# Second experts' rows weighted on chip and scatter-added in DRAM, first gathers moved into the routes, first low parts moved to VectorE

## What was changed

The second experts' rows are weighted by a per-row factor on ACT, and an indirect DMA with an add puts each 128-row tile on `sums` in DRAM, which the second cross-attention has filled with `X`. Each such DMA waits for the one before it. The two weights and two experts of a token lie behind its row in `tokens1` (rows of 260 values); the route stores them there. The finish is one DMA on SP and one on ACT, from `sums` to the output. Both routes issue the gathers of the first two tiles before their block ends. The low parts of the first expert's weights move from POOL, in the route, to DVE, at the start of the first experts.

```diff
+def gather_first(pool, keep, t):
+    for m in range(SUB0):
+        at = SUB0 * t + m
+        pool.indirect_dma_start(
+            keep.xs0[0:ROWS0, t % 2, m, :], None, keep.tokens0,
+            bass.IndirectOffsetOnAxis(ap=keep.source[0:ROWS0, at:at + 1], axis=0),
+            bounds_check=S * B - 1, oob_is_err=True).then_inc(keep.ld_xs0[t % 2], 16)
+def gather_second(pool, keep, t):
+    pool.indirect_dma_start(
+        keep.xs1[:, t % 2, :], None, keep.tokens1,
+        bass.IndirectOffsetOnAxis(ap=keep.source[:, t:t + 1], axis=0),
+        bounds_check=S * B - 1, oob_is_err=True).then_inc(keep.ld_xs1[t % 2], 16)
...
 (route, POOL)
-            if not second:
-                for k in range(FC):
-                    c = f0_piece(k)
-                    pool.wait_ge(a_hi, k + 1)
-                    pool.tensor_tensor(w_lo[:, 0, c], raw[:, 0, c], w_hi[:, 0, c].bitcast(F32),
-                                       ALU.subtract).then_inc(g_lo, 1)
+            if second:
+                pool.wait_ge(st_tail, 16)
+            pool.wait_ge(d_step, steps["source"])
+            for t in range(2):
+                if second:
+                    gather_second(pool, keep, t)
+                else:
+                    gather_first(pool, keep, t)
...
 (second route, SP)
+                sp.wait_ge(d_step, steps["weights"])
+                    sp.dma_start(keep.tokens1.rearrange("(s b) d -> b s d", b=B)[:, :, D:ROW],
+                                 tail[0:B, :, :]).then_inc(st_tail, 16)
...
 (first experts, DVE, ahead of its loop)
+            for k in range(FC):
+                dve.tensor_tensor(w_lo[:, 0, piece(k)], raw[:, 0, piece(k)], w_hi[:, 0, piece(k)].bitcast(F32),
+                                  ALU.subtract).then_inc(d_w, 1)
...
 (second experts)
-            def store(b):
-                sp.wait_ge(d_y, done(b.s))
-                sp.dma_start(keep.outs1.rearrange("(t r) d -> t r d", r=R)[b.s],
-                             ys[:, b.u, :]).then_inc(st_y[b.u], 16)
+                if t + 2 < TILES1:
+                    pool.wait_ge(s_xT, reuse(t + 2))
+                    pool.wait_ge(d_share, reuse(t + 2))
+                    gather_second(pool, keep, t + 2)
+                pool.wait_ge(a_y, done(t))
+                if t > 0:
+                    pool.wait_ge(st_y[(t - 1) % 2], 16 * ((t - 1) // 2 + 1))
+                    pool.sem_inc(g_y, 1)
                 pool.indirect_dma_start(
+                    keep.sums, bass.IndirectOffsetOnAxis(ap=keep.target[:, t:t + 1], axis=0), ys[:, t % 2, :], None,
+                    bounds_check=keep.sums.shape[0] - 1, oob_is_err=True,
+                    compute_op=ALU.add).then_inc(st_y[t % 2], 16)
+            def out(b):                                  # ACT
+                act.wait_ge(d_y, done(b.s))
+                act.wait_ge(g_y, reuse(b.s))
+                act.activation(ys[:, b.u, :], yb[:, b.u, :], ACT.Identity,
+                               scale=share[:, b.u:b.u + 1]).then_inc(a_y, 1)
+            def share_of(b):                             # DVE
+                dve.wait_ge(ld_x[b.u], b.loaded)
+                dve.wait_ge(a_y, reuse(b.s))
+                dve.scalar_tensor_tensor(out=picked[:, :], in0=xs[:, b.u, D + 2:ROW], scalar=keep.te[:, at],
+                                         in1=xs[:, b.u, D:D + 2], op0=ALU.is_equal, op1=ALU.mult,
+                                         accum_out=share[:, b.u:b.u + 1]).then_inc(d_share, 1)
...
 (second cross-attention, SP)
+            def store_x(b):
+                sp.wait_ge(d_x3, done(b.s))
+                sp.dma_start(keep.sums[0:S * B, :].rearrange("(s b) d -> s b d", b=B)[b.s],
+                             X[0:B, b.s, :]).then_inc(st_x3, 16)
...
 (finish: the gathers, the sums on DVE and the 16 stores are gone)
+            sp.dma_start(out[0:HALF, :], keep.sums[0:HALF, :]).then_inc(stored, 16)
+            act.dma_start(out[HALF:2 * HALF, :], keep.sums[HALF:2 * HALF, :]).then_inc(stored, 16)
```

More of the change, by code:

```diff
@@ L49 @@
 TOPK = 32
+ROW = D + 4
 EPS = 1e-5
@@ L882, in route @@
         diff, ex, den, rden = sb("diff", [P, S, E]), sb("ex", [P, S, E]), sb("den", [P, S]), sb("rden", [P, S])
-        idx = sb("idx", [P, 2, S])
+        tail = sb("tail", [P, S, ROW - D])
+        weights, chosen = tail[:, :, 0:2], tail[:, :, 2:4]
+        lost = sb("lost", [P, TILES1])
+        st_tail = sem("st_tail")
         hot = sb("hot", [P, 2, S, E])
@@ L915, in route @@
             ld_w, folded, a_fold = sem("ld_w"), sem("folded"), sem("fold")
-            ld_f, a_hi, g_lo = [sem("ld_f0"), sem("ld_f1")], sem("f_hi"), sem("f_lo")
-            raw, w_hi, w_lo = keep.f0_raw, keep.f0_hi, keep.f0_lo
+            ld_f, a_hi = [sem("ld_f0"), sem("ld_f1")], sem("f_hi")
+            raw, w_hi = keep.f0_raw, keep.f0_hi
         LG, V8, I8, W2, gath = keep.LG, keep.V8, keep.I8, keep.W2, keep.gath
@@ L965, in _ @@
             link(dve.reciprocal(rden[A], den[A]))
-            link(dve.tensor_tensor(W2[A], ex[A, :, 0:2].rearrange("p s j -> p j s"),
-                                   rden[A].unsqueeze(1).to_broadcast([B, 2, S]), ALU.mult))
+            if second:
+                link(dve.tensor_tensor(weights[A], ex[A, :, 0:2], by8(rden[A], [B, S, 2]), ALU.mult), "weights")
+            else:
+                link(dve.tensor_tensor(W2[A], ex[A, :, 0:2].rearrange("p s j -> p j s"),
+                                       rden[A].unsqueeze(1).to_broadcast([B, 2, S]), ALU.mult))
             dve.wait_ge(s_counts, 1)
             dve.wait_ge(g_ones, 5)
-            link(dve.tensor_copy(run[0][A, PAD:PAD + S, :], ps[A, P:2 * P].rearrange("p (s e) -> p s e", e=E)))
+            link(dve.tensor_copy(run[0][:, PAD:PAD + S, :], ps[:, P:2 * P].rearrange("p (s e) -> p s e", e=E)))
             at, step = 0, 1
             while step < S:
-                link(dve.tensor_tensor(run[1 - at][A, PAD:PAD + S, :], run[at][A, PAD:PAD + S, :],
-                                       run[at][A, PAD - step:PAD + S - step, :], ALU.add))
+                link(dve.tensor_tensor(run[1 - at][:, PAD:PAD + S, :], run[at][:, PAD:PAD + S, :],
+                                       run[at][:, PAD - step:PAD + S - step, :], ALU.add))
                 at, step = 1 - at, 2 * step
@@ L979, in _ @@
             if second:
-                link(dve.tensor_tensor(full[A], by8(run[at][A, PAD + S - 1, :], [B, E, FULL1]),
-                                       keep.view("thresholds")[A].unsqueeze(1).to_broadcast([B, E, FULL1]), ALU.is_gt))
-                link(dve.tensor_reduce(upto[0][A, PADE:PADE + E], full[A], AX.X, ALU.add))
+                link(dve.tensor_tensor(full[:], by8(run[at][:, PAD + S - 1, :], [P, E, FULL1]),
+                                       keep.view("thresholds").unsqueeze(1).to_broadcast([P, E, FULL1]), ALU.is_gt))
+                link(dve.tensor_reduce(upto[0][:, PADE:PADE + E], full[:], AX.X, ALU.add))
                 au, step = 0, 1
                 while step < E:
-                    link(dve.tensor_tensor(upto[1 - au][A, PADE:PADE + E], upto[au][A, PADE:PADE + E],
-                                           upto[au][A, PADE - step:PADE + E - step], ALU.add))
+                    link(dve.tensor_tensor(upto[1 - au][:, PADE:PADE + E], upto[au][:, PADE:PADE + E],
+                                           upto[au][:, PADE - step:PADE + E - step], ALU.add))
                     au, step = 1 - au, 2 * step
-                link(dve.tensor_scalar(base[A], upto[au][A, PADE - 1:PADE + E - 1], float(TILE1), None, ALU.mult))
+                link(dve.tensor_scalar(base[:], upto[au][:, PADE - 1:PADE + E - 1], float(TILE1), None, ALU.mult))
                 link(dve.tensor_tensor(rank[A], rank[A], base[A].unsqueeze(1).to_broadcast([B, S, E]), ALU.add))
[L992 to L996, removed]
+                link(dve.tensor_tensor(below[:], upto[au][:, PADE:PADE + E].unsqueeze(1).to_broadcast([P, TILES1, E]),
+                                       by8(keep.view("fills")[:, 0:TILES1], [P, TILES1, E]), ALU.is_le))
+                link(dve.tensor_reduce(te[:], below[:], AX.X, ALU.add))
             for j in range(2):
@@ L1016, in _ @@
                 link(dve.tensor_tensor(steep[A], steep[A], gone[A], ALU.add))
-                link(dve.scalar_tensor_tensor(out=tile[A], in0=idx[A], scalar=float(SUB0), in1=steep[A],
+                link(dve.scalar_tensor_tensor(out=tile[A], in0=chosen[A].rearrange("p s j -> p j s"), scalar=float(SUB0), in1=steep[A],
                                               op0=ALU.mult, op1=ALU.add))
@@ L1027, in _ @@
             if second:
-                link(dve.tensor_copy(gath[A], slot[A]))
-            else:
-                link(dve.scalar_tensor_tensor(out=slot[A], in0=idx[A], scalar=float(CAP), in1=slot[A],
-                                              op0=ALU.mult, op1=ALU.add))
+                link(dve.tensor_scalar(keep.tile_expert[:], te[:], float(E1 - 1), None, ALU.min))
```

(160 more changed lines are left out.)

16 lines of the change are left out of this document (9 added, 7 removed).

## The computation

```python
# first mixture: 8 experts, capacity 500, gelu, weighted sum scattered back
moe = zeros.at[padded_ids].add(exp_out * padded_probs[:, None])
x = hidden_after_attn + moe
# second mixture: 4 experts, softmax over 4, top two, no capacity
w, i = top_k(softmax(gelu(z @ rW1 + rb1) @ rW2 + rb2), 2)
out = x3 + sum over j of w[:, j] * (gelu(z @ We1[i_j] + be1[i_j]) @ We2[i_j] + be2[i_j])
```

## Where the time went without the edit

| what | us |
|---|---|
| time, median of 3 runs (lowest, highest) | 978.55 (978.18, 979.13) |
| the profiled execution's own time, its span | 978.2, 976.4 |
| PE busy | 763.8 (78%) |
| POOL busy | 407.8 (42%) |
| last logits of the first router written, `source` of the first route written | 283.7, 316.7 |
| first matmul of the first experts | 334.34 |
| second experts, first row transposed to last row written (28 tiles) | 727.8 to 922.8 |
| the finish: first gather, last sum on DVE | 926.4, 973.6 |

### Profiler output for the unedited kernel

One profiled execution on the slowest core, in us unless ns is written; L12 is line 12 of the kernel. 1 busy time (PEld: TensorE's weight loads), 2 busy tenths in 40 slices (PEclk: granted clock), 3 DMA queues, 4 the chain that ended last, 5 costly groups with the idle time before them and its releaser, 6 DMA issues. The chain is left out here.

```text
span 976.4 us, 18187 instructions
## 1 busy us (share of the span) xinstructions
PE 763.8 (78%) x4868; PEld 627.8 (64%) x4869; DVE 563.3 (58%) x1483; ACT 330.6 (34%) x812; POOL 407.8 (42%) x499
## 2 busy tenths in 40 slices
PE   5899996399853399999993688869449999999700
PEld 4688885134542299999993466746428999999600
DVE  0599993396659166766661466723655555555333
ACT  1355552143422144444430233336203333333200
POOL 4244431352534677777531577516211111111076
PEclk9599997555755599999997799978659999999955
DMA  6233320700132524444003456735114443444133
GB/s 190 73 99 100 110 85 9 45 0 1 42 128 102 150 72 147 139 136 138 26 28 101 138 171 202 206 114 210 58 64 119 139 145 120 148 140 125 55 102 101
DMA packets 72147, 104.39 MB, mean 107 GB/s; under 512 B 22989, under 2 KB 56174, under 8 KB 71086
## 3 DMA queue, kind: packets, MB, share of 16 engines
q1 hardware_dynamic: 60954, 87.94, 29.0%
q0 software_dynamic: 9536, 14.38, 6.6%
q10 hardware_dynamic: 1620, 1.64, 0.6%
HBM read 90.38 MB, written 13.50 MB: 106 GB/s over the span
## 5 line engine op out<-in xcount | busy, mean ns | idle before, releaser
L1170 POOL TENSOR_TENSOR f_lo<-f_raw,f_hi 128x512 fp32r<-128x512 f32 x56 | 89.6, 1609 | 39.4 <-ACT f_hi L1196 39.3
L1393 POOL DMA_INDIRECT f_xs<-tokens,source x28 | 28.4, 1014 | 170.0 <-PE f_ps_x L1482 144.7
L1240 DVE CAST f_h_hi<-f_g 128x500 fp32r<-128x500 f32 x64 | 39.3, 614 | 61.4 <-ACT f_g L1212 61.1
L1307 PE MATMUL f_ps_y<-f_lo,f_h_hi 128*125 128x256 f32 x256 | 72.1, 282 | 0.0
L1307 PE MATMUL f_ps_y<-f_hi,f_h_hi 128*125 128x256 f32 x256 | 72.0, 281 | 0.0
L1307 PE MATMUL f_ps_y<-f_hi,f_h_lo 128*125 128x256 f32 x256 | 71.8, 281 | 0.0
L1212 ACT ACTIVATE f_g<-f_ps_h 128x500 f32<-128x500 f32 x64 | 37.6, 589 | 98.3 <-PE f_ps_h L1289 98.2
L1519 PE MATMUL f_ps_y<-w_hi,f_h_hi 128*128 x224 | 65.5, 293 | 1.2 <-DVE f_h_lo L1448 1.2
L1519 PE MATMUL f_ps_y<-w_hi,f_h_lo 128*128 x224 | 63.4, 283 | 0.0
L1519 PE MATMUL f_ps_y<-w_lo,f_h_hi 128*128 x224 | 63.3, 283 | 0.0
L1407 ACT ACTIVATE f_g<-f_u 128x512 f32<-128x512 f32 x56 | 35.4, 632 | 72.8 <-DVE f_u L1432 72.8
(11 more groups left out here) (266 smaller groups left out, 2184.7 us busy)
## 6 DMA issues: line engine op xcount, KB each, us to landing
f_raw<-in_w_f SPq DMA_DIRECT2D x8, 2048.0 KB, 9.4
f_b<-in_be SPq DMA_DIRECT2D x28, 512.0 KB
f_raw<-in_w_f SPq DMA_DIRECT2D x16, 512.0 KB, 5.7
ctxT<-in_ctxT SPq DMA_DIRECT2D x16, 361.0 KB, 3.0
e_ctxT<-in_ctxT SPq DMA_DIRECT2D x16, 361.0 KB, 4.6
ctxN<-in_ctx SPq DMA_DIRECT2D x16, 256.0 KB, 2.8
e_ctxN<-in_ctx SPq DMA_DIRECT2D x16, 256.0 KB
outs<-f_ys SPq DMA_DIRECT2D x8, 500.0 KB
```

The costliest lines, as they stand in the source:

```text
L1170: pool.tensor_tensor(w_lo[:, b.u, c], raw[:, b.u, c], w_hi[:, b.u, c].bitcast(F32), ALU.subtract).then_inc(g_w, 1)
L1240: dve.tensor_copy(h_hi[:, f % RING, :], g[:, f % 2, :]).then_inc(d_hh, 1)
L1307: mm = pe.matmul(ps_y[b.u][0:R, m * D:(m + 1) * D], l, r, start=(f == 0 and k == 0 and m % 2 == 0), stop=(f == FC - 1 and k == 2), skip_gr ...
```

## Expected

The prediction took POOL's 32 finish gathers, 50 us, to bound the kernel's end. From 978.55 us it subtracted 37 (finish), 3 (first route) and 1.5 (second route) and added 2 (second experts): about 939 us, range 931 to 953.

## Timing with the edit

Change in run time: +9.8%.

The changed kernel takes 1074.32 us (median; 1071.87 to 1080.51) against 978.84 us for the kernel before in the same runs: ratio 1.098, 95% interval 1.092 to 1.103. It is 95 us slower, where 39 us faster was forecast.

A forecast was written before the change was run, and what follows sets the result against it.

The forecast's parts named there:

- The finish: Kernel's end after the last bias add at 922.8 us: 50 us of POOL gathers go, end near 939, gain 37 us.
- each fits into the period: Second experts: chained scatters, 1.1 us issue and some 4 landing each, fit within the 7 us a tile lasts.
- 1 to 3 us for the second experts: Second experts: allowance in all for delays from scaling and factor, stores of `X` included; 2 us in the sum.
- The copy: Finish, `sums` to output: 1.64 MB, starting near 930 us and taking 8 to 10 us.
- the landing: Finish, last scatter-add: 2 us estimated from a gather, 4 allowed for the read and add.
- leaving the block: Finish, between the last scatter-add's landing and the copy's start: about 1.5 us.
- the 37 of the sum: Kernel's end: 37 us gained, the largest term subtracted from 978.55 us.
- The first route: Route before first experts: eight DVE steps give back about 7.5 us, `source` ready near 309; gathers hold the block until 322.
- the 3 us of gain: First experts' start: after eight low parts on DVE, first matmul near 331 us in place of 334.3.
- The second route: Start of the second experts: an estimated gain of 1 to 2 us, 1.5 in the sum.
- The slower end that the prediction named: Second experts: chained scatter-adds land after 9 us or more, giving about 985 us; chance of slower 0.03.
- Scaling and factor on DVE and ACT: Second experts: they delay the hidden rows' split by about half a microsecond, most taken by PE's slack.

## Review

### Why the prediction was wrong

**What failed: the scatter was weighed against the period, not placed in its queue.** The prediction said that "at 1.1 us of issue and some 4 of landing each fits into the period", and allowed 1 to 3 us for the second experts; they lost 129.5. Issue and landing were within what was allowed: the issue takes 1.58 us, and the scatter-add lands 3.8 us after it starts, against 5.1, so the chain of scatter-adds never bound. But POOL works in order. The scatter-add of tile t waits for PE's output of tile t, and the gather of tile t+3 stands behind it; PE's transpose of tile t+3 stands ahead of its output of tile t+1. So each output waits for the one before it by way of DVE, ACT, POOL and a DMA: 10.55 us a turn at full clock, 11.7 in the mean, against 6.73 us. Before the change POOL held nothing but gathers, each released by an early transpose: one issued at 854.8 landed about 3.9 us later and was wanted at 867.1. This was to be seen in the diff.

**The main cause, shown.** Issuing the gather of tile t+3 ahead of the scatter-add of tile t, and the factor on DVE ahead of the split of the next rows and the bias add, and nothing else, brings the changed kernel from 1074.3 to 949.2 us, a tile from 11.7 to 6.72 us. The order on POOL alone brings 1014.9 us; the factor's order alone 1074.1, nothing. Both orders tie the gather to the output before; POOL's is the later one, and behind it the other is hidden. A kernel that has no scatter at all, the one before with its gather made to wait until the store of three tiles earlier has landed, takes 1076.0 us.

**Of the 129.5 us that the second experts lose, about 30 are clock.** This is an estimate from the timelines. 25 turns of the ring at full clock, each 3.82 us above the 6.73 of a tile before, make 95.5 us. The mean turn of 11.73 in place of 10.55 makes 29.5 more. The first tile, from its transpose to its bias add, takes 18.7 us in place of 14.8. PE's busy time says the same: the same matmuls keep it busy 237.4 us in place of 191.5, at a granted clock of 0.87 in place of 0.97 of 2.4 GHz. Not all of these 46 us are clock, since at 1.00 a turn still has 7.24 us busy, and a tile before 6.7. The low clock goes with the wait in every turn: the four kernels measured that have one show 0.86 to 0.88 in this stage, the three that have none, the kernel before among them, 0.96 to 0.97.

**The finish, right, with the end of the block mis-sized.** From the last bias add to the end 16 us were expected in place of 53.6; it is 18.6. The copy takes 7.8 us, not 8 to 10. The scaling, until the scatter starts, takes 1.4 us in place of 0.4, and its issue 1.55 in place of 1.1. After the issue the forecast had 4 us for the landing and 1.5 to leave the block, in sum 5.5; it is 7.8. The last scatter-add lands 3.9 us after its issue starts, which is 2.3 after its end, and the copy starts only 5.5 us after that. So the landing was charged too much, and leaving the block too little:

```profile
1055.84 1.55 POOL L1430 DMA_INDIRECT sums<-f_ys,target  x1 [3.96 <-ACT f_ys L1460]
1065.23 0.65 SPq L2020 DMA_DIRECT2D out<-sums  x1
```

The gain of 35.0 us is there, near the 37 of the sum.

**The first route, right in its first half.** Without POOL's low parts beside them DVE's small operations take 0.18 us in place of 1.19, and `source` is ready at 309.9 (309 was forecast). The Trainium skill, page "GPSIMD Engine Reference", sections "Specifications" and "Key points", says that POOL shares its SBUF interfaces with VectorE and contends with DVE instructions in a 2-port mode or with two SBUF inputs. The trace agrees that POOL's work slows DVE here, and the slowed operations include ones with a single input. The second half failed: the gathers were to hold the block open until 322 us, and the next one opens only at 328.2. The last gather's issue ends at 323.7, its rows land at 326.6, and the block opens 1.6 us after that. So the 3 us of gain became a loss of 0.6. Nor was it to be had the other way: with the gathers back behind the route and all else as in the kernel of 949.2 us, the time is 946.9 us, no different beyond the noise, and the first matmul comes 25.1 us after `source` in place of 25.2.

**The second route gained nothing,** where 1 to 2 us were expected. The next block opens 3.5 us after the last of its two gathers was issued (726.3 to 729.8), which is 1.5 us after its rows have landed. From the router's last logits to the first transpose it is 31.3 us, as before.

**The slower end that the prediction named did not come either.** It had each scatter-add land only after 9 us or more, at 985 us in all; its own term, 28 tiles of 2 us more on top of 939, makes 995. They land in 3.8 us, and the time is above both.

**Scaling and factor on DVE and ACT, charged with half a microsecond a tile,** cost nothing in the steady turn once both orders are turned round: a tile takes 6.72 us, before 6.73. They do cost at the start of the stage, where the third gather waits for the first tile's factor and PE 2.1 us for its rows. With the time of 949.2 us that kernel is 10 us above the forecast. Read from its one profile, the second experts make 2.8 of it (199.8 us in place of 195.0, where 2 were charged), the tail about as much (18.8 us in place of 16), and the starts of both stages 4.5, the gain that did not come.

### What to carry to other kernels

When a change puts an operation that waits for a result into a queue which so far only fetched ahead, write down for one turn which instruction stands behind which on every engine: an in-order queue gives its wait to all that comes after it. Issue prefetches ahead of the consumer's last step, and see that what frees their buffers (here a tiny factor on DVE) is not itself behind that step. Even a short wait in every turn may cost more than itself: with 1.0 us of it a turn took 8.5 us in place of 6.73, and 10.3 where the clock was 0.83. And a second tie shows only when the first is gone.

### What the runs showed of the hardware

- An indirect DMA with an add, 128 rows of 1 KB onto DRAM, is issued in 1.58 us, a gather of 128 rows of 1040 bytes in 1.05. Counted from the start of its issue the first lands in 3.7 to 4.0 us. The second experts' gathers land in 2.9 us (median) in the changed kernel, and in 3.9 in the kernel before and 4.0 in that of 949.2 us. The Trainium skill, page "DMA: Bandwidth & Descriptors", section "Anatomy of one DMA — SWDGE (gpsimd) path", fits about 2.0 us and the bytes over 436 GB/s, by which an estimate for the 128 KB of such a DMA is 2.3 us; the trace has 3.8 for the scatter-add, and it decides.
- A block whose POOL ends on gathers that nobody waits for opens the next one 3.5 to 4.4 us after the last is issued. In both routes that is 1.5 to 1.6 us after the rows have landed, and with no gather at the end of the first route the next block opened 1.5 us after the route's last instruction. This fits an end of the block that waits for the landing, but that was not tried by itself. Behind the last scatter-add, whose landing POOL does wait for, the next block's copies start 5.5 us after it has landed; why, no run shows.
- A copy of 1.64 MB from DRAM to DRAM, half on SP and half on ACT, takes 7.8 us up to the end of the span.
- Between turns of the same kernel the granted clock went between 1.00 and 0.86 of 2.4 GHz. The 0.86 is a mean of two levels: in the turn from 867.98 us it is 1.00 from 870 to 872 us and 0.50, which is 1.2 GHz, from 876 to 878. PE had stood idle from 869.7 to 872.8 and then worked with hardly a pause. When the clock fell, one output matmul went from 0.28 to 0.41 us.
